# Edge counting interleaved with the five earliest products

## The diff under test

Six tiles of edges are counted first, then x is transposed, and then come the products a.rel0, a.rel1, a.rel2, qg0 and qg1, with two of the other 60 tiles behind each half of a weight piece. The five products and T.a use the first four banks of PSUM in turn with themselves; the counts have three banks of the other half, packed as 1536 columns, and z the fourth, with two slots instead of three. VectorE runs four tiles and then the split of the piece three ahead; ScalarE and GpSimd do the same with the attributes and the queries. The column sums and the turning of the counts come behind the first and the second piece of a.root. Loops over tiles are unrolled. The buffers of the edge attributes' parts, of `w1p`, `z1` and of the raw queries move to places that are free then.

```diff
-UNITS = (["qg0", "qg1"]
-         + [f"{l}.{w}" for l in "ab" for w in ("rel0", "rel1", "rel2", "root", "hg", "al1", "al2")]
+UNITS = (["a.rel0", "a.rel1", "a.rel2", "qg0", "qg1"] + [f"a.{w}" for w in ("root", "hg", "al1", "al2")]
+         + [f"b.{w}" for w in ("rel0", "rel1", "rel2", "root", "hg", "al1", "al2")]
...
-JOBS = (["counts", "qg0", "qg1", "T.a"]
-        + ["a.rel0", "countT", "countrow", "a.rel1", "a.rel2", "a.root", "T.a.h", "a.hg", "a.al1", "T.a.qi", "a.al"]
+JOBS = (["T.a", "a.rel0", "a.rel1", "a.rel2", "qg0", "qg1", "counts", "countrow", "countT"]
+        + ["a.root", "T.a.h", "a.hg", "a.al1", "T.a.qi", "a.al"]
...
+EARLY = UNITS[:5]
+BEFORE, PER_PIECE = 6, 4
+ROOT_JOB = JOBS.index("a.root")
+SECOND = {"counts", "countrow", "countT"}
+
+
+def half(j):
+
+    if j <= ROOT_JOB:
+        return int(JOBS[j] in SECOND)
+    return (j - ROOT_JOB) % 2
 
 
...
+        def groups_from(a, b):
+
+            return [n for n in range(TILES // GROUP) if a <= GROUP * n < b]
+
+        def next_tiles(p):
+
+            return BEFORE + PER_PIECE * (p + 1), BEFORE + PER_PIECE * (p + 2)
...
+            def piece(p):
+
+                w = d["weights"].rearrange("(u k p) f -> u p k f", k=2, p=P)
+                if p >= PIECES:
+                    sp.wait_ge(w_lo, p - PIECES + 1)
+                sp.dma_start(raw[:, p % PIECES], w[p]).then_inc(raw_here[p % PIECES], 16)
...
+            for p in range(PIECES * len(EARLY)):
+                a, b = next_tiles(p)
+                piece(p + PIECES)
+                for n in groups_from(a + 2 - (2 if p == 0 else 0), b + 2):
+                    attributes(n)
+            weights(unit("a.hg"), unit("a.al2") + 1)
...
+            split_to(0, 0)
+            norm_std(0)
             columns("a")
+            split_to(0, 2)
+            act.wait_ge(q_here, 32)
+            for p in range(PIECES * len(EARLY)):
+                if p % PIECES == PIECES - 1:
+                    name = EARLY[p // PIECES]
+                    if name[:2] == "qg":
+                        i = int(name[2])
+                        split_parts(name, by_tile(d["qg_parts"][0][i * N:(i + 1) * N]), i)
+                    else:
+                        take(name, xr[:, int(name[-1]), 0])
+                split_to(0, p + PIECES)
+                for n in groups_from(*next_tiles(p)):
+                    attributes(n)
+                if p < KB:
+                    act.activation(qhi[:, p], qraw[p // 3][:, p % 3], ACT.Copy).then_inc(q_hi, 1)
+            ready(act, "counts")
+            act.activation(cT.rearrange("p t c -> p (t c)")[:, 0:1024], count_out(0, 1024), ACT.Copy).then_inc(act_took, 1)
+            act.wait_ge(z_read, TILES)
+            act.wait_ge(edge_cst_here, 48)
+            act.activation(ew[:], ew[:], ACT.Sigmoid, bias=b2e[:, 0:1]).then_inc(act_step, 1)
+            steps[0] += 1
+            ready(act, "countT")
+            act.activation(cnt[:].rearrange("p t c -> p (t c)")[:, 0:1024], flat(job("countT"), 1024), ACT.Copy).then_inc(act_took, 1)
 
             for l, L_ in enumerate("ab"):
                 if l:
                     columns("b")
...
+            def count_hot(e):
+
+                k = e % GROUP
+                if e >= GROUP:
+                    dve.wait_ge(oh_used, e - GROUP + 1)
+                dve.tensor_scalar(oh[:, k, 0:N], codes[:, CODES:], idf[:, 0, e:e + 1], None, ALU.is_equal)
+                dve.tensor_scalar(oh[:, k, N:], codes[:, 0:CODES], idf[:, 1, e:e + 1], None, ALU.is_equal).then_inc(oh_here, 1)
+
+            def edge_logit(e):
+
+                dve.wait_ge(z_here, e - e % 2 + 2)
+                if e >= 2:
+                    dve.wait_ge(z_read, e - 1)
+                dve.scalar_tensor_tensor(z1[:, e % 2], z_out(e, H4), 0.0, w2e[:], ALU.max, ALU.mult,
+                                         accum_out=ew[:, e:e + 1]).then_inc(z_read, 1)
+
+            def edge_tile(e):
+
+                count_hot(e)
+                if e >= 2 and e % 2:
+                    edge_logit(e - 3)
+                    edge_logit(e - 2)
+
+            for e in range(BEFORE):
+                edge_tile(e)
+                if e == 0:
...
             columns("a")
+            split_to(0, 2)
+            for p in range(PIECES * len(EARLY)):
+                for e in range(PER_PIECE):
+                    edge_tile(BEFORE + PER_PIECE * p + e)
+                if p % PIECES == PIECES - 1:
+                    name = EARLY[p // PIECES]
+                    if name[:2] == "qg":
+                        split_parts(name, int(name[2]))
+                    else:
+                        take(name, xr[:, int(name[-1]), 1])
+                split_to(0, p + PIECES)
+            for e in range(2):
+                edge_logit(TILES - 2 + e)
+            ready(dve, "counts")
+            dve.tensor_copy(cT.rearrange("p t c -> p (t c)")[:, 1024:1536], count_out(1024, 1536)).then_inc(dve_took, 1)
+
+            ready(dve, "countrow")
+            dve.tensor_scalar(two(inv), rows(job("countrow"), 0), 1.0, None, ALU.max).then_inc(dve_took, 1)
+            dve.wait_ge(dve_took, taken("countrow", 1))
+            dve.wait_ge(act_took, taken("counts", 0))
+            step(dve.reciprocal(inv, inv))
+            step(dve.tensor_tensor(norm[:, 0], cT[:, 0], inv, ALU.mult))
+            step(dve.tensor_tensor(norm[:, 1], cT[:, 1], inv, ALU.mult))
+            ready(dve, "countT")
+            dve.tensor_copy(cnt[:].rearrange("p t c -> p (t c)")[:, 1024:1536],
+                            flat(job("countT"), 1536)[:, 1024:1536]).then_inc(dve_took, 1)
...
-                if j >= 2:
-                    wait_upto(j - 2)
+                before = [i for i in range(j) if half(i) == half(j)]
+                if before:
+                    wait_upto(before[-1])
...
-                    ins.then_inc(w_used, 1)
+                        if kk:
+                            ins.then_inc(w_used, 1)
+                        if between:
+                            between(i, kk)
...
+            def count_tile(k, first, last):
+
+                for t, a, b, alone in ((0, 0, 512, True), (0, 512, 768, False), (1, 0, 256, False), (1, 256, 768, True)):
+                    ins = pe.matmul(count_out(t * D + a, t * D + b), oh[:, k, t * P:(t + 1) * P], oh[:, k, N + a:N + b],
+                                    start=first and (t, a) != (1, 0), stop=last, skip_group_check=not alone)
                 return ins
 
+            def edge_tile(e):
+
+                k = e % GROUP
+                pe.wait_ge(oh_here, e + 1)
+                count_tile(k, e == 0, e == TILES - 1).then_inc(aux_done if e == TILES - 1 else oh_used, 1)
+                if e >= 2:
+                    pe.wait_ge(z_read, e - e % 2)
+                if e == 0:
                     pe.wait_ge(w1_split, 1)
                 if k == 0:
+                    pe.wait_ge(ea_split, e // GROUP + 1)
+                pe.matmul(z_out(e, EW), eap[0:EK, e // GROUP % 2, k * P:(k + 1) * P], w1p[0:EK], start=True, stop=True).then_inc(z_here, 1)
+
+            for e in range(BEFORE):
+                edge_tile(e)
+            turn_rows("a")
+            for n, name in enumerate(EARLY):
+
+                def between(i, kk, n=n):
+                    for e in range(2):
+                        edge_tile(BEFORE + PER_PIECE * (PIECES * n + i) + 2 * kk + e)
+
                 open_job(name)
+                if name[:2] == "qg":
+                    if name == "qg0":
+                        pe.wait_ge(set_up, 4)
+                        pe.wait_ge(bias_here, 1)
+                        pe.wait_ge(q_lo, KB)
+                    add_bias(name, picked("bg"))
+                    batch = slice(int(name[2]) * N, (int(name[2]) + 1) * N)
+                    product(unit(name), name, lambda i, kk: (qhi[:, 2 * i + kk, batch], qlo[:, 2 * i + kk, batch]), False, True, between)
+                else:
+                    product(unit(name), name, turned("a"), True, True, between)
...
+            def sum_counts():
+
                 open_job("countrow")
+                wait_taken(pe, "counts")
...
+            def between_root(i, kk):
+
+                if (i, kk) == (0, 1):
+                    sum_counts()
+                elif (i, kk) == (1, 1):
+                    turn_counts()
```

More of the change, by code:

```diff
@@ L233, in build @@
         half_bias = r(7168, D)
-        qraw = g(0, KB, B * L)
+        qraw = [v.rearrange("p a b -> p (a b)").rearrange("p (k n) -> p k n", k=KB // 2) for v in (cnt[:], nat[:])]
         cT = g(4608, NT, NREL * N)
@@ L240, in build @@
         craw_codes = g(9216, CODES + N)
-        eap = r(8448, 2, GROUP * P)
-        w1p = r(9216, EW)
-        z1 = g(3072, GROUP, H4)
+        eap = r(10240, 2, GROUP * P)
+        w1p = r(11008, EW)
+        z1 = g(10240, 2, H4)
         craw = g(4608, C_ID)
@@ L269, in flat @@
         def flat(j, n):
-            s = 4 * (j % 2)
+            s = 4 * half(j)
             return ps[:, s:s + 4, :].rearrange("p b c -> p (b c)")[:, 0:n]
```

(197 more changed lines are left out.)

## What the kernel has to compute

```python
def _rgcn(x, W_rel, W_root, bias, src, dst, etype):
    n = x.shape[0]
    xr = jnp.einsum('ni,rio->rno', x, W_rel)
    msg = xr[etype, src]
    out = x @ W_root + bias
    for r in range(NUM_RELATIONS):
        m = etype == r
        s = jax.ops.segment_sum(jnp.where(m[:, None], msg, 0.0), dst, num_segments=n)
        c = jax.ops.segment_sum(m.astype(x.dtype), dst, num_segments=n)
        out = out + s / jnp.maximum(c, 1.0)[:, None]
    return out
...
qg = jnp.einsum('blf,gf->blg', q, Wg[:, F:]) + bg
...
ew = jax.nn.sigmoid(jax.nn.relu(edge_attr @ edge_W1 + edge_b1) @ edge_W2 + edge_b2)
```

## The kernel as it stood

| | before |
|---|---|
| time, median of 3 runs | 1343.74 us (1343.48 to 1345.29) |
| time of the profiled execution | 1343.92 us |
| its span | 1342.2 us |
| PE busy | 1198.1 us (89%) |
| PE weight loads (PEld) | 1042.5 us (78%) |
| DVE busy | 946.1 us (70%) |
| ACT busy | 629.9 us (47%) |
| POOL busy | 489.5 us (36%) |
| mean granted TensorE clock | 0.968 |

### Its profile

One profiled execution on the slowest core, in us unless ns is written; L12 is line 12 of the kernel. 1 busy time (PEld: TensorE's weight loads), 2 busy tenths in 40 slices (PEclk: granted clock), 3 DMA queues, 4 the chain that ended last, 5 costly groups with the idle time before them and its releaser, 6 DMA issues.

```text
span 1342.2 us, 18407 instructions
## 1 busy us (share of the span) xinstructions
PE 1198.1 (89%) x6090; PEld 1042.5 (78%) x6090; DVE 946.1 (70%) x1384; ACT 629.9 (47%) x753; POOL 489.5 (36%) x428
## 2 busy tenths in 40 slices
PE   5789998999999989999889766798899899999896
PEld 3468977667699777677878766796899899999885
DVE  6995626999654279996755997483775688888555
ACT  2244325777533257775333434342233456555431
POOL 2420001889600039894001880030100367777200
PEclk9999998999999989999999888999999899999998
DMA  6327527333055263332433320151355755555240
GB/s 192 115 86 259 163 79 226 95 95 94 18 172 188 74 185 95 94 95 72 140 106 151 96 71 12 32 181 36 128 174 161 249 150 161 154 153 151 72 142 23
DMA packets 52349, 165.75 MB, mean 123 GB/s; under 512 B 6162, under 2 KB 8800, under 8 KB 52032
## 3 DMA queue, kind: packets, MB, share of 16 engines
q1 hardware_dynamic: 41392, 116.57, 28.9%
q0 software_dynamic: 8544, 42.47, 10.2%
q10 hardware_dynamic: 2352, 5.87, 1.2%
HBM read 155.46 MB, written 7.86 MB: 122 GB/s over the span
## 4 chain that ended last, share of the span: by engine, by line
PE 67%; DVE 15%; DMA 6%; ACT 5%; issue 4%; POOL 2%; SPq 1%; ACTq 0%; DVEq 0%; POOLq 0%
PE ps L1399 28%; PE ps L1560 11%; PE ps L1548 6%; PE ps L1672 5%; DVE R L1170 4%; PE ps L1660 4%; PE ps L1626 3%; DMA G<-hA_rows,src_col 3%; PE ps L1459 3%; PE ps L1532 2%; DVE wlo L954 2%; PE ps L1449 1%; DMA G<-in_L_gnn_query_embs 1%; DMA raw<-in_weights 1%; DVE G L1106 1%
## 5 line engine op out<-in xcount | busy, mean ns | idle before, releaser
L954 DVE TENSOR_TENSOR wlo<-raw,whi 128x1536 fp32r<-128x1536 f32 x108 | 196.7, 1827 | 147.0 <-ACT whi L688 146.0
L1106 DVE TENSOR_TENSOR G<-ps,G 128x768 f32<-128x768 f32 x256 | 241.5, 957 | 21.3 <-ACT ps L803 10.8
L588 POOL TENSOR_TENSOR raw<-G 128x768 f32<-128x768 f32 x128 | 233.3, 1824 | 59.5 <-PE ps L1560 24.6
L688 ACT ACTIVATE whi<-raw 128x1536 fp32r<-128x1536 f32 x108 | 160.2, 1486 | 196.8 <-PE ps L1399 179.4
L803 ACT ACTIVATE ps<-ps 128x768 f32<-128x768 f32 x256 | 203.2, 795 | 60.1 <-PE ps L1548 59.8
L1548 PE MATMUL ps<-R 128*128 128x384 f32 x512 | 204.9, 484 | 10.2 <-DVE G L1106 6.6
L1560 PE MATMUL ps<-raw,cst 128*128 128x384 f32 x512 | 208.1, 490 | 2.7 <-ACT raw L797 1.4
L1399 PE MATMUL ps<-whi,thi 128*128 128x384 f32 x672 | 175.8, 342 | 28.9 <-DVE wlo L954 11.9
L1399 PE MATMUL ps<-wlo,thi 128*128 128x384 f32 x672 | 173.8, 340 | 0.0
L1399 PE MATMUL ps<-whi,tlo 128*128 128x384 f32 x672 | 173.7, 339 | 0.0
L1548 PEld LDWEIGHTS ps<-R 128*128 128x128 f32 x512 | 98.4, 196 | 81.3 <-DVE G L1106 10.4
(11 more groups left out here) (166 smaller groups left out, 1628.9 us busy)
## 6 DMA issues: line engine op xcount, KB each, us to landing
raw<-in_weights SPq DMA_DIRECT2D x108, 768.0 KB, 4.5
G<-in_L_gnn_query_embs SPq DMA_DIRECT2D x64, 192.0 KB, 5.0
R<-qg_parts SPq DMA_DIRECT2D x32, 192.0 KB, 3.7
R<-hg_parts SPq DMA_DIRECT2D x24, 192.0 KB, 3.0
G<-in_edges POOLq DMA_DIRECT2D x22, 192.0 KB, 3.6
G<-in_edge_attr_T SPq DMA_DIRECT2D x22, 147.0 KB
G<-in_att_rgat POOLq DMA_DIRECT2D x1, 3072.0 KB, 9.5
G<-in_query_T SPq DMA_DIRECT2D x2, 768.0 KB, 6.5
```

The source lines that it names most:

```text
L588: pool.tensor_tensor(psumm[:, s], prod[:, k % 4, 0], prod[:, k % 4, 1], ALU.add).then_inc(sum_done[s], 1)
L688: act.activation(whi[:, p % PIECES], raw[:, p % PIECES], ACT.Copy).then_inc(w_hi, 1)
L954: dve.tensor_tensor(wlo[:, p % PIECES], raw[:, p % PIECES], whi[:, p % PIECES], ALU.subtract).then_inc(w_lo, 1)
L1106: dve.tensor_tensor(two(prod[:, k % 4, a]), slot(k, a), two(qrep[:, s, a]), ALU.mult).then_inc(mul_done[turn_of(k, a)[0]], 1)
```

## Timing with the edit

Slower: a run takes 2.6% more time than it did.

The kernel became slower: 1378.39 us (1375.51 to 1382.79, 4 runs) against 1343.61 us (1342.44 to 1345.29) before, a ratio of 1.026 (95% interval 1.023 to 1.029), 35 us. I had forecast 1351 us. The direction holds, and the time lies well above the range.

A forecast was written before the change was run, and what follows sets the result against it. PE's floor was 111.5 us, but a ring of waits set about 8.4 us per piece: fifteen pieces 126 us, takes near 7 us, from a start at 39 us. Root's counterpart start, 171 against 163 us, gave +8 us: 1351 us, range 1340 to 1361.

The forecast's parts named there:

- this ring: In the merged loop, VectorE waits for ScalarE's whi, ScalarE for PE to finish the piece, PE for VectorE: about 8.4 us each.
- forecast of slower: Whole kernel: slower by over 0.2%, at a chance of 0.68; 1351 us predicted.
- net of +8 us: Counterpart of root's start at 171 us against 163 us before, with what follows unchanged.
- about 8.4 us for each piece, not 7.43: Merged loop, each piece: 5.6 us hand-overs, 1.7 us one-hots and logits, 1.0 us count and z; 7.43 is PE's pace.
- one-hot pair at 0.52 us: VectorE, after the wlo in each piece: 0.52 us claimed for each of two one-hot tiles.
- The takes: Merged loop: they put 0.8 us into three rings and about 2 us into two, near 7 us.
- The start: Set-up, normalisation, T.a and first splits: puts z7, in the first piece's second half, at 39 us.
- What follows is unchanged: After root's start: no change claimed, with the inverse counts ready within root's 12.7 us.
- strongest counter-case: Merged loop: splits and tiles overlap, PE sets 7.43 us per piece, 15 us come back, 1337 us; faster had chance 0.23.

## Afterwards

### Why the time came out longer than predicted

**The main cause is a ring of waits through three engines, and it is shown.** VectorE's queue ran four edge tiles and then the low part (wlo) of the weight piece three ahead. That needs ScalarE's high part (whi), which needs TensorE to be through with the very piece it was at; TensorE in turn needed VectorE's next one-hots and logits. VectorE stood idle for 3.0 us in an ordinary piece, 36.6 us in 13 waits, and then made TensorE wait. With VectorE's subtraction moved behind the next two tiles alone, the kernel took 1345.75 us instead of 1378.39 (ratios to the kernel before 1.001 and 1.026), and the step of a piece fell from 9.03 us in the later pieces to TensorE's own 7.37 us. That undoes about 33 of the 35 us.

**The forecast of slower, for this ring, was right; its net of +8 us was too small.** Point by point:

- *"about 8.4 us for each piece, not 7.43"*. This is the step that failed, as a size. The mechanism was right and the sum of its parts too: with GpSimd's subtraction for the attributes cut to 8 of 384 columns, the step was 8.32 us. But in the changed kernel the steps were 9.03 us in later pieces and 10.1 us in the first ones. I had taken the one-hot pair at 0.52 us, from a stretch without GpSimd. GpSimd's subtraction gets its data at the moment when VectorE's subtraction runs, takes 2.15 us instead of 0.99, and the one-hot behind takes 1.02 us instead of 0.28; in the first six pieces the second one-hot takes 1.20 us, beside GpSimd's subtraction for the queries. With the attributes' subtraction cut the kernel took 1364.75 us: this term is 14 us. The same collision could be read in the trace of before, where a one-hot of 0.97 us stands beside a GpSimd row of 0.99 us at 33.4 us, and TensorE waits 0.56 us behind it.
- The Trainium skill, "SBUF — State Buffer", section "Who interferes with whom", says that VectorE and GpSimd share one pair of ports that is held for a whole instruction, by a VectorE instruction with two SBUF inputs against GpSimd's reads and by `tensor_scalar` in a fast mode, and that the order of issue decides who waits. The trace agrees: the wlo subtraction, first by 0.45 us, kept its 1.76 us while GpSimd's grew to 2.15 us. With VectorE's subtraction moved, GpSimd's came first in one piece by 0.03 us; it took 1.01 us and VectorE's 2.60 us.
- *The takes, the reading of a product's results out of PSUM before the next of the five may open, put in "near 7 us"*. This is the second term that was too small, together with the clock, which I left out. Four of the five lie between the first piece and the last; I had 3 x 0.8 + 2 = 4.4 us for them, and the steps across them and behind them were 11.1 us longer than ordinary ones. In two of these steps TensorE waited 2.4 us for one-hots, and then halves of 2.13 us took 3.18 us (from 72.93 us) and 3.40 us (from 106.57 us); in the 10 us windows around them the granted clock was 0.83 and 0.66, so part of each ran at the lower level of 1.2 GHz. The step across the first query product's end, with its takes and bias, was 166.54 - 154.48 = 12.06 us. How much of the 11.1 us is the clock alone no run separates.
- *The start puts the first piece's second half at 39 us*: it began at 40.7 us. *"What follows is unchanged"*: true to 0.1 us from the added sums of a.root (the counts times the relation products) to the end.

The sum closes. The 14 steps from 40.73 to 184.66 us, from the first piece's second half to the last one's, took 143.9 us where I had 14 x 8.4 + 4.4 = 122.0. Of the 21.9 us too few, the collisions are 14 x 0.73 for the attributes (9.05 - 8.32) and 6 x 1.03 for the queries (10.08 - 9.05), 16.4 us, less 1.1 us since the bare ring was 8.32 us and not 8.4; the other 6.6 us are the takes and the clock. With the attributes' subtraction cut the same 14 steps were 14.2 us shorter, 10 in the ring itself and 4 in the steps with takes. The start adds 1.7 us. The stretch from a.root's bias to the added sums was 18.9 us, where before it was 13.2 and 3.9 moved into it: 1.8 us, as its first piece took 5.61 us and not 4.16, at a granted clock of 0.83 from 190 to 200 us. Together with the 8 us of the forecast they are the 33 us of the trace.

**The strongest counter-case, pieces at TensorE's pace with 1337 us, had the right pace once the ring was broken, and the wrong time.** The pace was then 7.37 us, but the kernel only came level with the one before. The trace accounts for it. The first product waits for the normalisation and begins at 35.2 us; by then the kernel before has counted 21 tiles, this one 6, and 15 tiles at 0.785 us are 11.8 us. From there to a.root's opening it takes 123.5 us where 15 pieces at TensorE's pace are 110.6, for the takes, the biases, the first piece at a low clock (a half of 4.18 us, where 0.59 was granted from 20 to 40 us) and three waits for attributes. Before, a.root opened at 163.03 us; here it opens at 158.75 us, but with 3.9 us of sums and turning moved into it: 162.7 us. The normalisation itself begins at 24.9 us, right behind GpSimd's low part of the biases (22.94 to 24.76 us), for which VectorE stood idle for 3.5 us: it waits since its result goes into the buffer that the raw biases come in. That the start is what eats the gain was read from the traces, not tried in a run.

### What to carry to other kernels

When two chains are interleaved, list for each in-order queue what its next wait needs. If a refill for a piece three ahead is released by the end of the piece in work, put it behind work that is ready by then, or the queue closes a ring and every buffer ahead of it runs dry. Price a step of such a ring with its neighbours running: the collision with a helper engine cost 14 us on the path, and about 2 us once VectorE was off it.

### What the runs showed of the hardware that I had not expected

VectorE and GpSimd delayed each other in every step between two pieces, in lockstep, since the same event releases both: GpSimd's subtraction of 32 by 384 took 2.15 us and not 0.99, and the next VectorE one-hot 1.02 and not 0.28 us. Cutting GpSimd's to 8 columns took the one-hot back to 0.28 us, but its own row still lasted 1.29 us, until VectorE's was over. In the chain of waits VectorE's wlo subtraction appears as 1.50 us of issue; only the timeline names it.
